# A graph layer kernel: GpSimd's sums of squares placed behind its scales, graph 0 mixed in halves of its rows, and TensorE given transposes to do ahead of g

**Profile.** One profiled execution on the slowest core, in us unless ns is written; L12 is line 12 of the kernel. 1 busy time (PEld: TensorE's weight loads), 2 busy tenths in 40 slices (PEclk: granted clock), 3 DMA queues, 4 the chain that ended last, 5 costly groups with the idle time before them and its releaser, 6 DMA issues.

```text
span 544.4 us, 9904 instructions
## 1 busy us (share of the span) xinstructions
PE 498.0 (91%) x3131; PEld 438.5 (81%) x3131; DVE 412.8 (76%) x1184; ACT 368.3 (68%) x723; POOL 353.9 (65%) x505
## 2 busy tenths in 40 slices
PE   8777789989898998989899998989899898989977
PEld 7566578978888897878888787888889788888966
DVE  6676787978787887878788787878879777865645
ACT  3757485958677686867768585877768586754443
POOL 4443767694949679494957759495866949393634
PEclk9897999999999999999999999999999999999999
DMA  8000002020020202002020201102020100101011
GB/s 291 19 6 35 1 1 78 1 65 14 1 78 2 78 1 77 2 9 71 1 78 2 78 1 39 41 1 79 1 78 2 39 1 1 40 2 40 0 40 39
DMA packets 18589, 19.50 MB, mean 36 GB/s; under 512 B 614, under 2 KB 18026, under 8 KB 18538
## 3 DMA queue, kind: packets, MB, share of 16 engines
q1 hardware_dynamic: 18538, 18.88, 11.0%
HBM read 10.49 MB, written 8.39 MB: 35 GB/s over the span
## 4 chain that ended last, share of the span: by engine, by line
PE 39%; POOL 24%; ACT 22%; DVE 9%; issue 5%; DMA 1%; POOLq 0%; DVEq 0%; ACTq 0%
POOL sum_sq L316 11%; POOL rel_lo L305 6%; PE ps_C L1001 6%; PE ps_C L1003 6%; PE ps_C L1008 6%; ACT att L433 5%; ACT ps_B L426 4%; POOL att L297 4%; DVE rel L724 4%; PE ps_A L1082 4%; PE ps_A L1083 3%; ACT rel_hi L468 3%; POOL att L301 3%; ACT tT_hi L459 3%; ACT squares L472 2%
## 5 line engine op out<-in xcount | busy, mean ns | idle before, releaser
L305 POOL TENSOR_TENSOR rel_lo<-rel,rel_hi 128x512 fp32r<-128x512 f32 x64 | 81.7, 1298 | 58.6 <-ACT rel_hi L468 58.3
L297 POOL TENSOR_SCALAR att<-att,row_inv 128x512 f32<-128x512 f32 x64 | 44.6, 698 | 72.9 <-DVE row_inv L677 72.8
L682 DVE TENSOR_TENSOR attT_lo<-ps_A,attT_hi 128x512 fp32r<-128x512 f32 x60 | 40.2, 689 | 33.6 <-ACT attT_hi L440 33.6
L440 ACT ACTIVATE attT_hi<-ps_A 128x512 fp32r<-128x512 f32 x60 | 34.3, 594 | 44.1 <-PE ps_A L985 44.0
L985 PE MATMUL ps_A<-ident,att 128*128 128x128 f32 x240 | 35.7, 281 | 23.2 <-POOL att L301 22.1
L468 ACT ACTIVATE rel_hi<-rel 128x512 fp32r<-128x512 f32 x64 | 40.3, 629 | 21.4 <-DVE rel L724 20.1
L409 ACT ACTIVATE g<-x1p,bias,rstd 128x256 f32<-128x256 f32 x64 | 34.9, 596 | 27.2 <-POOL bias L275 27.2
L985 PEld LDWEIGHTS ps_A<-ident,att 128*128 128x128 f32 x240 | 26.5, 143 | 29.8 <-issue 27.9
L668 DVE CUSTOM_DVE_ANT_0 e<-ps_B,adj_sb 128x512 f32<-128x512 f32 x62 | 42.6, 686 | 10.0 <-ACT ps_B L426 10.0
L292 POOL TENSOR_TENSOR h_lo<-h,h_hi 128x512 fp32r<-128x512 f32 x32 | 40.9, 1299 | 10.6 <-ACT h_hi L403 10.6
L660 DVE CUSTOM_DVE_ANT_0 h_Wa<-ps_B,h 128x256 f32<-128x256 f32 x128 | 46.2, 419 | 0.4 <-ACT h L395 0.4
(11 more groups left out here) (140 smaller groups left out, 1585.6 us busy)
## 6 DMA issues: line engine op xcount, KB each, us to landing
x_sb<-in_x SPq DMA_DIRECT2D x16, 512.0 KB, 4.6
out<-y_out SPq DMA_DIRECT2D x15, 512.0 KB, 3.2
adj_sb<-in_adj SPq DMA_DIRECT2D x1, 1024.0 KB, 7.6
out<-y_out SPq DMA_DIRECT2D x2, 256.0 KB, 2.2
w_stage<-in_L_gnn_W SPq DMA_DIRECT2D x1, 256.0 KB
w_stage<-in_L_gnn_Wv SPq DMA_DIRECT2D x1, 256.0 KB, 4.6
w_stage<-in_L_gnn_Wq SPq DMA_DIRECT2D x1, 256.0 KB, 8.4
w_stage<-in_L_gnn_Wk SPq DMA_DIRECT2D x1, 256.0 KB, 9.0
```

Source lines behind the costliest of these rows:

```text
L297: pool.tensor_scalar(att[:, t, :], att[:, t, :], row_inv[:, t:t + 1], 1.0, ALU.mult, ALU.mult).then_inc(scaled[t], 1)
L305: pool.tensor_tensor(rel_lo[:, t, :], rel[:, t, :], rel_hi[:, t, :].bitcast(F32), ALU.subtract).then_inc(rel_lo_done[t], 1)
```

**Timings so far.**

| | before |
|---|---|
| median of 3 runs | 550.34 us (546.98 to 551.28) |
| profiled execution, its own time | 546.94 us |
| its span in the profile | 544.4 us |
| mean granted clock of TensorE | 0.987 |
| busy: PE | 498.0 us (91%) |
| busy: DVE | 412.8 us (76%) |
| busy: ACT | 368.3 us (68%) |
| busy: POOL | 353.9 us (65%) |

**Task.**

```python
def _L0_gnn_ref(x, W, a, beta, mask):
    h = einsum('bnc,cf->bnf', x, W)
    s1, s2 = einsum('bnf,f->bn', h, a[:F, 0]), einsum('bnf,f->bn', h, a[F:, 0])
    e = leaky_relu(s1[:, :, None] + s2[:, None, :], negative_slope=0.2)
    att = softmax(e * mask[None, :, :], axis=2)
    h_prime = einsum('bij,bjf->bif', att, h)
    return elu(h_prime + beta * h)

def _L1_gnn_ref(neuron_states, adjacency, Wq, Wk, Wv):
    q, k, v = (einsum('bnd,ed->bne', neuron_states, w) for w in (Wq, Wk, Wv))
    rel = adjacency.T[None, :, :] * einsum('bnd,bmd->bnm', q, k)
    rel = rel / norm(rel, axis=2, keepdims=True)
    return einsum('bnm,bmd->bnd', rel, v)

h = maximum(layernorm(x), 0.0)
x = x + _L0_gnn_ref(h, L0_gnn_W, L0_gnn_a, L0_gnn_beta, adj)
h = maximum(layernorm(x), 0.0)
x = x + _L1_gnn_ref(h, adj, L1_gnn_Wq, L1_gnn_Wk, L1_gnn_Wv)
```

**Change tried.** On GpSimd each step scales rows 2 and 3 ahead of the sums of squares, makes both halves of the second norm's factors ahead of the inverse norm, and scales rows 0 and 1 ahead of both low parts of rel. On PE each step turns the sum of squares behind the last output tile. On VectorE the last low part of the turned rows comes ahead of the sum of norms, and the first half of the projection ahead of the output. Ahead of the steps, graph 0's mix product is made in two halves of 256 rows (`first_mix`), each with its own high and low parts and its own two tiles of y (`first_y`); the number of idle transposes changes, with 46 new ones behind the product G; and the lists of graphs 0 to 2 are reordered on all engines.

```diff
@@ -165,6 +165,14 @@
         def cols(t):
             return slice(t * P, (t + 1) * P)
 
+        def mix_ps(part, b):
+
+
+            return half_rows(ps_C, part) if b.index == 0 else ps_C[:, part, :]
+
+        def mix_part(mix, part, b):
+            return mix[:, :, part * C:(part + 1) * C] if b.index == 0 else mix[:, part, :]
+
         def two(half):
             return slice(2 * half, 2 * half + 2)
 
...
@@ -328,16 +335,15 @@
             def step(last, cur, nxt, later, coming):
                 rel_low(2, last)
                 rel_low(3, last)
-                if not last.final:
-                    sum_squares(last)
                 if nxt:
                     scale_and_add_beta(2, nxt)
                     scale_and_add_beta(3, nxt)
+                if not last.final:
+                    sum_squares(last)
                 if cur:
                     moments1(0, cur)
+                    moments1(1, cur)
                 inverse_norm(last)
-                if cur:
-                    moments1(1, cur)
                 if later:
                     lower_h0(0, later)
                     lower_h0(1, later)
@@ -347,11 +353,9 @@
                     moments0(coming)
                 if later:
                     scale_and_add_beta(0, later)
+                    scale_and_add_beta(1, later)
                 if cur:
                     rel_low(0, cur)
-                if later:
-                    scale_and_add_beta(1, later)
-                if cur:
                     rel_low(1, cur)
 
             g0, g1, g2, g3 = (Graph(b) for b in range(4))
@@ -360,24 +364,24 @@
             lower_h0(0, g0)
             lower_h0(1, g0)
             pool.wait_ge(beta_done, 1)
+            moments0(g1, (1,))
             for t in range(NT):
                 scale_and_add_beta(t, g0)
-            moments0(g1, (1,))
             lower_h0(0, g1)
             lower_h0(1, g1)
             moments0(g2)
 
+            scale_and_add_beta(0, g1)
             moments1(0, g0)
             moments1(1, g0)
-            scale_and_add_beta(0, g1)
             lower_h0(0, g2)
             scale_and_add_beta(1, g1)
+            scale_and_add_beta(2, g1)
             lower_h0(1, g2)
-            scale_and_add_beta(2, g1)
+            scale_and_add_beta(3, g1)
             residual(g0)
-            scale_and_add_beta(3, g1)
+            rel_low(0, g0)
             moments0(g3)
-            rel_low(0, g0)
             rel_low(1, g0)
             scale_and_add_beta(0, g2)
             scale_and_add_beta(1, g2)
@@ -443,7 +447,7 @@
             def upper_mix(c, b):
                 wait(act, y_done[1], b.before)
                 act.wait_ge(mix_done[c], b.now)
-                act.activation(mix_hi[:, c, :], ps_C[:, c, :], ACT.Copy).then_inc(mix_hi_done[c], 1)
+                act.activation(mix_part(mix_hi, c, b), mix_ps(c, b), ACT.Copy).then_inc(mix_hi_done[c], 1)
 
             def exp_of_y(half, b):
                 wait(act, v_lo_done[half], b.before)
@@ -564,14 +568,14 @@
             scores(2, g0)
             exponent(1, g0)
             scores(3, g0)
+            exponent(2, g0)
             upper_attT(0, g0)
-            exponent(2, g0)
+            exponent(3, g0)
             upper_attT(1, g0)
-            exponent(3, g0)
+            normalise0(0, g1)
             upper_attT(2, g0)
+            normalise0(1, g1)
             upper_attT(3, g0)
-            normalise0(0, g1)
-            normalise0(1, g1)
             upper_h0(0, g1)
             upper_h0(1, g1)
             upper_mix(0, g0)
@@ -580,13 +584,15 @@
             copy_s2(g1)
             scores(0, g1)
             exp_of_y(0, g0)
+            exponent(0, g1)
             exp_of_y(1, g0)
             upper_G()
             normalise0(0, g2)
             normalise0(1, g2)
+            scores(1, g1)
             normalise1(0, g0)
-            scores(1, g1)
-            exponent(0, g1)
+            upper_h0(0, g2)
+            upper_h0(1, g2)
             normalise1(1, g0)
             scores(2, g1)
             exponent(1, g1)
@@ -594,11 +600,9 @@
             upper_gT(1, g0)
             scores(3, g1)
             exponent(2, g1)
+            exponent(3, g1)
             upper_tT(0, g0)
             upper_tT(1, g0)
-            exponent(3, g1)
-            upper_h0(0, g2)
-            upper_h0(1, g2)
             upper_v(0, g0)
             upper_attT(0, g1)
             upper_v(1, g0)
...
@@ -684,7 +688,7 @@
 
             def lower_mix(c, b):
                 dve.wait_ge(mix_hi_done[c], b.now)
-                dve.tensor_tensor(mix_lo[:, c, :], ps_C[:, c, :], mix_hi[:, c, :].bitcast(F32),
+                dve.tensor_tensor(mix_part(mix_lo, c, b), mix_ps(c, b), mix_part(mix_hi, c, b).bitcast(F32),
                                   ALU.subtract).then_inc(mix_lo_done[c], 1)
 
             def elu_min(half, b):
@@ -774,13 +778,12 @@
                     statistics1(1, cur)
                 if nxt:
                     lower_attT(2, nxt)
+                    lower_attT(3, nxt)
                 sum_norms(last)
-                if nxt:
-                    lower_attT(3, nxt)
+                if later:
+                    project(0, later)
                 output(0, last)
                 output(1, last)
-                if later:
-                    project(0, later)
                 if nxt:
                     lower_mix(0, nxt)
                 if later:
@@ -846,6 +849,7 @@
             project(0, Graph(0))
             project(1, Graph(0))
             lower_WvT()
+            statistics0(Graph(1), (1,))
             dve.wait_ge(adj_in, DMA)
             g0, g1, g2, g3 = (Graph(b) for b in range(4))
             masked_max(0, g0)
@@ -854,39 +858,38 @@
             masked_max(2, g0)
             invert_sum(1, g0)
             masked_max(3, g0)
+            invert_sum(2, g0)
             lower_attT(0, g0)
-            invert_sum(2, g0)
+            invert_sum(3, g0)
             lower_attT(1, g0)
-            invert_sum(3, g0)
-            statistics0(g1, (1,))
+            project(0, g1)
             lower_attT(2, g0)
             lower_attT(3, g0)
-            project(0, g1)
             project(1, g1)
+            lower_mix(0, g0)
             statistics0(g2)
-            lower_mix(0, g0)
             lower_mix(1, g0)
 
             masked_max(0, g1)
             elu_min(0, g0)
             elu_max(0, g0)
+            invert_sum(0, g1)
             statistics1(0, g0)
             elu_min(1, g0)
             elu_max(1, g0)
             statistics1(1, g0)
             lower_G()
             masked_max(1, g1)
-            invert_sum(0, g1)
-            masked_max(2, g1)
-            invert_sum(1, g1)
             lower_gT(0, g0)
             lower_gT(1, g0)
+            invert_sum(1, g1)
+            masked_max(2, g1)
             masked_max(3, g1)
             invert_sum(2, g1)
+            project(0, g2)
+            invert_sum(3, g1)
             lower_tT(0, g0)
             lower_tT(1, g0)
-            invert_sum(3, g1)
-            project(0, g2)
             lower_v(0, g0)
             lower_attT(0, g1)
             project(1, g2)
...
@@ -918,10 +921,10 @@
                         tr = pe.transpose(dst[:, c * C + r * P:c * C + (r + 1) * P], src[:, r, cols(c)], ident[:])
                 return tr
 
-            def keep_busy(n):
+            def keep_busy(n, banks=ps_A):
 
                 for _ in range(n):
-                    pe.transpose(idle_ps, ident[:], ident[:])
+                    pe.transpose(banks[:, 1, 0:P], ident[:], ident[:])
 
             def make_Wa():
                 pe.wait_ge(turned_copied, 1)
@@ -1008,11 +1011,35 @@
                         mm = pe.matmul(dst, h0_hi[:, j, cols(c)], attT_lo[:, j], start=False, stop=j == NT - 1)
                     mm.then_inc(mix_done[c], 1)
 
+            def first_mix(half, between=None):
+
+                if half == 0:
+                    for p in range(2):
+                        pe.wait_ge(h0_lo_done[p], 1)
+                for t in (2 * half, 2 * half + 1):
+                    pe.wait_ge(attT_lo_done[t], 1)
+                h0_hi, h0_lo = h0_parts[0]
+                half_cols = slice(half * C, (half + 1) * C)
+                for c in range(CT):
+                    mm = product(mix_ps(half, g0)[:, c, :], [both(h0_hi, h0_lo, j, cols(c)) for j in range(NT)],
+                                 [both(attT_hi, attT_lo, j, half_cols) for j in range(NT)])
+                    if c == 0 and between:
+                        between()
+                mm.then_inc(mix_done[half], 1)
+
+            def first_y():
+                pe.wait_ge(W_lo_done, 1)
+                for t in range(NT):
+                    if t % 2 == 0:
+                        pe.wait_ge(mix_lo_done[t // 2], 1)
+                    mm = product(rows(ps_A, t), [both(mix_hi, mix_lo, c, cols(t)) for c in range(CT)],
+                                 [both(W_hi, W_lo, c) for c in range(CT)])
+                    if t % 2:
```

(34 more changed lines are left out.)

**Predicted.** TensorE was taken as the bound of the steady step, busy 29.62 of 31.26 us. Savings of 21 us in 14 steps and 6 us at the start, 27 us from 550.3, gave 523 us, between 517 and 532.

**Effect.** The kernel now needs 5.6% less time.

| | before | after |
|---|---|---|
| median | 550.3 us (546.98 to 551.28) | 518.72 us (518.16 to 519.46) |
| ratio | | 0.9437 [0.9395, 0.9479] |
| profiled execution, its own time | 546.94 us | 519.46 us |
| its span | 544.4 us | 517.7 us |

The kernel is 31.6 us faster by the medians. The two profiled executions lie 26.7 us apart in span: most executions of the kernel before take 1 to 5 us more than its profiled one, at a lower mean granted clock.

What follows compares the result with a forecast made beforehand.

Steps and rivals of the forecast that it cites:

- PE's wait for scaled rows: In each steady step, scaling ahead of the sums removes PE's wait of about 1.5 us: 21 us over 14 steps.
- this step of the argument: In each step, the norms, the output and its eviction hide under the mix product, about 5.6 us of PE.
- The start: Ahead of the steps, graph 0 mixed in halves and a held clock gain 6 us, the rest partly hidden behind VectorE.
- one of its reasons: At the start, transposes behind G should hold the clock for t and v; counted within the 6 us.
- The base: Whole kernel: the summed saving of 27 us was taken from 550.3 us, giving 523 us.

**Why the prediction was right, and where it was off.**

The forecast was 523 us (517 to 532); 518.72 us was measured, from 550.3.

**The main cause: PE's wait for scaled rows.** The forecast held that PE waited about 1.5 us a step for GpSimd, which added three tiles of squares before it scaled the rows that PE was to transpose, and that 14 steps would lose it: 21 us. This mechanism held, and it is the main cause of the shorter time: GpSimd now scales those rows ahead of the sums, and PE no longer waits for them. The wait fell from 22.1 us over the span to 0.4; 19.0 us of it lay in the 14 steps (1.36 us each) and the rest at the start. A step fell from 31.25 to 29.68 us, 20.4 us in 13 steps and 1.4 in the first, 21.8 us in all. With only the step lists of GpSimd, VectorE and TensorE changed, and the start as before, the kernel took 526.95 us, 23.3 us less than before, and that is most of the 31.6. The parts of the step are bound together. With the scales moved ahead of the sums and the transpose of the sums left where it was, the kernel became slower by 2.8%: PE then waited 2.06 us in one piece for the sums, and its clock fell in every second step. With the inverse norm put back ahead of the second norm's last factors, the changed kernel took 526.84 us, 8.1 us more. The moves on VectorE were not run by themselves.

**That 21.8 came so near to 21 is in part luck.** The forecast took the wait as gone and nothing in its place, since the mix product, 5.6 us of PE, would hide the norms, the output and its eviction. PE indeed never waits for the output in the steps, but this step of the argument failed at the next link: VectorE makes the second half of a projection behind the output, and PE has a new wait of about 0.45 us a step for the column of scores that comes of it, 5.8 us over 13 steps. Two gains that the forecast did not count made up for it. The waits for low parts of rel, 2.3 us, are gone, and PE's own busy time over these 13 steps fell from 385.13 to 379.45 us. The 13 steps of the kernel before and of the kernel after (length, busy us and instructions of PE, PEld, DVE, ACT and POOL, PE's clock, DMA share, GB/s):

```profile
84.94:491.21 406.27, 385.13 (x2446) 340.96 (x2445) 326.80 (x934) 292.93 (x580) 286.52 (x400) 1.00 0.10 32
```

```profile
75.95:461.85 385.90, 379.45 (x2445) 339.78 (x2445) 324.68 (x934) 295.54 (x579) 286.65 (x400) 1.00 0.11 34
```

Why the busy time fell was not tested. Matmuls that follow one another without a break overlap in the profile (groups of four that take 1.10 us each start 0.94 us apart), so that fewer breaks can show as less busy time; and their ends are modelled.

**The last graph was left out.** The last graph has no mix product behind its predecessor's output, and there PE waits 3.2 us for the output in one piece, where before it waited 1.6 and 1.2 us on either side of two transposes. Behind that wait the clock is at its lower level, and the last part of the span, from graph 15's mix product on, took 55.85 us instead of 53.19. The timelines around it, of the kernel before in its first profiled execution and in one of 551.31 us, and of the kernel after:

```profile
520.40 0.44 PE L1075 MATMUL ps_D<-ident,g 128*128 128x128 f32 x2 [1.61 <-DVE y_out L752]
522.02 0.88 PE L1075 MATMUL ps_D<-ident,g 128*128 128x128 f32 x6 [1.18 <-ACT g L409]
```

```profile
523.12 0.44 PE L1075 MATMUL ps_D<-ident,g 128*128 128x128 f32 x2 [1.60 <-DVE y_out L752]
524.74 1.54 PE L1075 MATMUL ps_D<-ident,g 128*128 128x128 f32 x6 [1.18 <-ACT g L409]
```

```profile
492.60 1.97 PE L1102 MATMUL ps_D<-ident,g 128*128 128x128 f32 x8 [3.23 <-DVE y_out L756]
...
495.42 0.63 PE L1109 MATMUL ps_A<-gT_hi,G_hi 128*128 128x512 f32 x1
```

In the kernel after, eight transposes take 1.97 us, and t's matmuls lie 0.43 us apart, the interval of 1.2 GHz; at full clock this trace has them 0.235 apart. The Trainium skill ("TensorE: Matmul & The Clock Gate", section "Wait — 56ns, not 53.3ns?") puts matmuls of 512 columns at 426.7 ns apart at 1.2 GHz and at 215.7 at 2.4; the first agrees, the second was 9% longer here. But the lower clock is not the change's alone. In two of five profiled executions the kernel before, with its two shorter waits, has it at the same place (six transposes in 1.54 us instead of 0.88), and its last part takes 55.52 and 55.33 us. Beside those the kernel after loses 0.3 to 0.5 us. So of the 2.7 us between the two first profiles most is a clock that the kernel before sometimes has as well; all three profiled kernels with the one long wait of 3.2 us have it too, which is too few to tell whether that wait makes the fall more frequent.

**The start was under-sized, and one of its reasons was wrong.** The forecast counted 6 us, for graph 0 mixed in two halves and for a higher clock, which 46 idle transposes ahead of g were to hold for t and v. Graph 1's mix product starts 7.6 us sooner (64.14 to 56.56 us), and with only what comes ahead of the steps changed the kernel took 539.47 us, 10.8 us less by the median. The product G starts at 32.30 us instead of 36.00; how much of this is due to the halves, and how much to the reordered lists and the other idle transposes, was not tested. The 46 transposes do hold the clock (1.00 instead of 0.66 ahead of g), but no gain can be told from it: without them the kernel took 518.97 us. VectorE's list, not t, sets when t's low part is made: it starts at 47.37 us without them and at 47.58 with them.

**The base.** The forecast subtracted a sum read from a profiled execution of 547 us from the median of 550.3. Between the two profiles the span fell by 26.7 us (21.8 in the steps and 7.6 at the start, less 2.7 at the end), which is nearly the 27 of the forecast; the other 4.9 of the 31.6 us lie between the medians and the profiled executions. In the kernel before the longer executions lose them at the two ends: in that of 551.31 us the clock was 0.74 from 24.5 to 46 us (0.82 in the first profiled one) and 0.94 instead of 1.00 in the last 54.6 us. With the changed start alone all executions took 539.2 to 540.7 us; but with the start as before and only the step lists changed all took 526.8 to 527.3, so that the narrower spread is not shown to come from the new start. Why some executions of the kernel before have the lower clock there and others do not stays open.

**What to carry to other kernels.**

Where the busiest engine waits once a step for work that stands behind something needed later, move both ends together: the producer's order and the place where the consumer takes the postponed result; the producer's order alone cost 2.8% here. Follow every list that the moved work touches to its next meeting point: what hides a postponed result from one consumer may not hide it from the next, and in the last pass of the pipeline it may be missing. Idle work that holds a clock is worth only what the engine it speeds up decides: ask first whether another engine's list ends last. Set a sum that was read from one profile against that profile's own time, not against a median.

**What the runs showed of the hardware.**

In the 13 steady steps of the kernel before PE waits 1.30 us in one piece and in some steps 0.15 us more, and the granted clock stays at 1.00. With the scales alone moved, a single wait of 2.06 us a step went with a clock of 0.95 over the 32 us around about every second step, and 13 steps took 420.05 us instead of 406.27. The price was more than the length of the waits: over these steps the waits grew by 8.9 us, and the time by 13.8. Near the end, the same two waits of 1.6 and 1.2 us left full clock in three profiled executions of the kernel before and the lower level in two; why is open. Whether the length of one wait or the sum of several close together matters was not tested.
